# Four graph layers on one core: ScalarE puts the attention mask into the bank that the turned scores are added to, and value products take two heads' columns

## The edit

ScalarE copies the transposed mask (float32, 128 x 512) from SBUF into the T bank before each turned tile; the turned matmul then adds to what lies in the bank, and the mask matmul is gone. The copy for tile t + 2 stands in ScalarE's order right behind the exponential of tile t. Two matmuls ahead of the loop write the two T banks once. Value products take the columns of two neighbouring heads, 66 in place of 33, and VectorE reads the half that belongs to the head.

```diff
+            def seed(g, t):
+                wait(act, exp_done, g, t - 2)
+                act.copy(ps[:, T + t % 2], f(mask_t[:, t % C])).then_inc(seeded.sem, 1)
...
             def start():
...
+                act.wait_ge(primed, 1)
+                seed(0, 0)
+                seed(0, 1)
...
             def slot(g, t, inside):
                 if inside(t):
                     exponent(g, t)
+                if inside(t + 2):
+                    seed(g, t + 2)
...
-                    bank = ps[:, O + m % 2, 0:C * (DH + 1)].rearrange("p (c d) -> p c d", c=C)
+                    bank = ps[:, O + m % 2, 0:2 * C * (DH + 1)].rearrange("p (c two d) -> p c two d", c=C, two=2)
+                    bank = bank[:, :, h - min(h, HEADS - 2)]
...
-                wait(pe, exp_done, g, t - 2)
+                wait(pe, seeded, g, t)
                 j, h = m // HEADS % BODY, m % HEADS
                 pe.matmul(ps[:, T + t % 2], stack[:, j, h, 1, c * P:(c + 1) * P], stack[:, j, h, 0],
-                          start=True, stop=False)
-                pe.matmul(ps[:, T + t % 2], ident_r[:], mask_t[:, c], start=False, stop=True).then_inc(t_ready.sem, 1)
+                          start=False, stop=True, skip_group_check=True).then_inc(t_ready.sem, 1)
...
+                two = min(h, HEADS - 2)
                 for c in range(C):
-                    last = pe.matmul(ps[:, O + m % 2, q * (DH + 1):(q + 1) * (DH + 1)],
-                                     prob[:, m % 4, c, q * P:(q + 1) * P], v_w[:, j, c, h],
+                    last = pe.matmul(ps[:, O + m % 2, 2 * q * (DH + 1):2 * (q + 1) * (DH + 1)],
+                                     prob[:, m % 4, c, q * P:(q + 1) * P],
+                                     v_w[:, j, c, two:two + 2].rearrange("p h d -> p (h d)"),
                                      start=c == 0, stop=c == C - 1)
...
             def start():
...
                 pe.wait_ge(identity, 1)
+                for bank in range(T, T + 2):
+                    last = pe.matmul(ps[:, bank], ident_r[:], mask_t[:, 0], start=True, stop=True)
+                last.then_inc(primed, 1)
```

More of the change, by code:

```diff
@@ L1546, in self_attention @@
         stacked = [count(f"stacked{m}", 16 * 3) for m in range(BHD)]
-        s_ready, masked_done, t_ready, exp_done = (count(n, BT) for n in ("s_ready", "masked_done", "t_ready", "exp_done"))
+        s_ready, masked_done, seeded, t_ready, exp_done = (count(n, BT) for n in (
+            "s_ready", "masked_done", "seeded", "t_ready", "exp_done"))
         low_hi, low_lo, row_ready, row_done, o_ready, rec_done, o_done = (count(n, BHD) for n in (
             "low_hi", "low_lo", "row_ready", "row_done", "o_ready", "rec_done", "o_done"))
-        filled, identity, stored = sem("t_filled"), sem("t_identity"), sem("t_stored")
+        filled, identity, primed, stored = sem("t_filled"), sem("t_identity"), sem("t_primed"), sem("t_stored")
         BODIES = BATCH // BODY
@@ L1678, in start @@
             def start():
-                credit(act, exp_done, xt_hi, qk_hi, v_done, row_done)
+                credit(act, exp_done, seeded, xt_hi, qk_hi, v_done, row_done)
                 act.copy(ident_r[:], ident[:]).then_inc(identity, 1)
+                act.wait_ge(primed, 1)
+                seed(0, 0)
+                seed(0, 1)
                 turned_x(0, 0)
```

## The program it belongs to

```python
def _L3_gnn_ref(h, W, adj):
    qkv = (h @ W).reshape(Bn, Nn, 3, H, HEAD_DIM).transpose(2, 0, 3, 1, 4)
    q, k, v = (qkv[0], qkv[1], qkv[2])
    mask = jnp.where(adj == 0, -jnp.inf, 0.0)
    scores = jnp.einsum('bhid,bhjd->bhij', q, k) / np.sqrt(HEAD_DIM) + mask
    attn = jax.nn.softmax(scores, axis=-1)
    out = jnp.einsum('bhij,bhjd->bhid', attn, v)
    return out.transpose(0, 2, 1, 3).reshape(Bn, Nn, OUT_DIM)
...
x = _layernorm(x + _L3_gnn_ref(x, L3_gnn_W, adj), axis=-1)
```

## Where the time went without the edit

| | before |
|---|---|
| median of 3 runs | 1560.01 us (1558.0 to 1561.21) |
| profiled execution, its own time | 1561.45 us |
| span of its profile | 1559.7 us |
| TensorE busy, whole span | 1394.7 us (89%) |
| VectorE busy | 893.7 us (57%) |
| ScalarE busy | 579.9 us (37%) |
| GpSimd busy | 284.6 us (18%) |
| granted TensorE clock, mean | 0.939 |

### One profiled run, no edit

The page is one execution under the profiler, slowest core; times in us unless marked ns, Lnnn a source line. Parts: engine busy times, 40 slices in busy tenths (PEclk is TensorE's granted clock), DMA queues, the critical chain, the costliest instruction groups (busy, mean ns, idle before and its releaser), DMA issues. The chain is left out here.

```text
span 1559.7 us, 25850 instructions
## 1 busy us (share of the span) xinstructions
PE 1394.7 (89%) x8157; PEld 1236.1 (79%) x8157; DVE 893.7 (57%) x2585; ACT 579.9 (37%) x1079; POOL 284.6 (18%) x334
## 2 busy tenths in 40 slices
PE   5799999995979979979988387778999999999997
PEld 3688888894858959959968376666999999999997
DVE  6723433434466766766767754874555565555553
ACT  2211112020255355455466133213444444444442
POOL 0044243313010120120100321451111111211001
PEclk9899999998799989989989588779999999999998
DMA  6010000001000000000000300004222232222210
GB/s 173 0 32 24 7 20 13 13 0 64 23 1 1 1 0 0 0 0 0 0 1 1 103 1 0 1 0 102 57 60 58 57 69 62 57 64 61 66 35 14
DMA packets 39353, 48.45 MB, mean 31 GB/s; under 512 B 5494, under 2 KB 23420, under 8 KB 39036
## 3 DMA queue, kind: packets, MB, share of 16 engines
q1 hardware_dynamic: 39292, 47.69, 12.2%
HBM read 18.31 MB, written 4.19 MB: 14 GB/s over the span
## 5 line engine op out<-in xcount | busy, mean ns | idle before, releaser
L1823 PEld LDWEIGHTS t_banks<-t_v,t_prob 128*128 128x128 f32 x2048 | 269.8, 193 | 21.9
L1710 DVE CUSTOM_DVE_ANT_0 t_masked<-t_banks,t_mask 128x512 f32<-128x512 f32 x256 | 176.2, 690 | 136.5 <-PE t_banks L1793 136.5
L1823 PE MATMUL t_banks<-t_v,t_prob 128*128 128x33 f32 x2048 | 250.8, 267 | 0.0
L1649 ACT ACTIVATE t_prob<-t_banks 128x512 f32<-128x512 f32 x256 | 153.1, 598 | 187.1 <-PE t_banks L1812 186.9
L876 ACT ACTIVATE d_gates<-d_banks,d_gate_bias 128x256 f32<-128x256 f32 (+2 forms) x312 | 158.7, 566 | 26.1 <-PE d_banks L98 22.3
L96 PE MATMUL d_banks<-d_h_split,d_wih_split 128*128 128x256 f32 (+2 forms) x312 | 105.4, 338 | 23.3 <-DVE d_h_split L927 18.6
L1810 PE MATMUL t_banks<-t_stack 98*128 98x512 f32 x256 | 116.9, 457 | 0.3 <-ACT t_stack L1676 0.3
L134 POOL TENSOR_SCALAR ln_var_eps<-ln_mean_var 128x4 f32<-128x4 f32 x48 | 13.0, 271 | 512.6 <-DVE ln_mean_var L126 512.6
L97 PE MATMUL d_banks<-d_h_split,d_wih_split 128*128 128x256 f32 (+2 forms) x312 | 103.4, 332 | 0.0
L98 PE MATMUL d_banks<-d_h_split,d_wih_split 128*128 128x256 f32 (+2 forms) x312 | 103.4, 331 | 0.0
L1793 PE MATMUL t_banks<-t_stack 96*128 96x512 f32 x256 | 101.4, 398 | 0.0
(11 more groups left out here) (351 smaller groups left out, 3386.7 us busy)
## 6 DMA issues: line engine op xcount, KB each, us to landing
t_stack<-t_qk SPq DMA_DIRECT2D x192, 128.0 KB, 2.4
x_all<-in_x SPq DMA_DIRECT2D x16, 256.0 KB, 5.4
xt<-in_xT SPq DMA_DIRECT2D x16, 256.0 KB, 2.7
out<-x_all SPq DMA_DIRECT2D x16, 256.0 KB, 2.3
s_adjt<-in_adjT SPq DMA_DIRECT2D x1, 1024.0 KB, 5.7
s_adj<-in_adj SPq DMA_DIRECT2D x1, 1024.0 KB, 7.9
d_at<-in_adjT SPq DMA_DIRECT2D x1, 1024.0 KB, 5.2
d_wih<-in_WihT SPq DMA_DIRECT2D x1, 1024.0 KB, 5.2
```

The costliest lines, as they stand in the source:

```text
L1649: act.activation(prob[:, m % 4, c], ps[:, T + t % 2], ACT.Exp, scale=-1.0).then_inc(exp_done.sem, 1)
L1710: dve.tensor_tensor_reduce(masked[:, t % 2], ps[:, S + t % 2], mask[:, c], 1.0, -BIG, ALU.add, ALU.min, low[:, m % 4, c:c + 1]).then_inc(m ...
L1823: last = pe.matmul(ps[:, O + m % 2, q * (DH + 1):(q + 1) * (DH + 1)], prob[:, m % 4, c, q * P:(q + 1) * P], v_w[:, j, c, h], start=c == 0, ...
```

## Measured

Faster: a run takes 1.3% less time than it did.

| | before | after |
|---|---|---|
| median | 1558.27 us (5 runs, 1552.61 to 1561.21) | 1537.89 us (5 runs, 1536.22 to 1560.83) |
| ratio | | 0.9866, 95% interval 0.985 to 0.9882 |
| granted TensorE clock, mean of an execution | 0.939 (profiled) | 0.915 to 0.921 in the four usual runs |

The kernel is 1.3% faster, about 20 us, where 36 us were forecast. The ratio leaves out the slowest execution of the changed kernel, 1560.83 us, and the first profile is of that one.

A forecast was written before the change was run, and what follows sets the result against it. TensorE was taken to bound the last layer: about 60 us of mask matmuls removed, 20 to 25 us given back by wider products, 2 us of waits, net 35 to 40 us saved. Forecast 1524 us, range 1503 to 1542.

The forecast's parts named there:

- TensorE sets the pace, and what leaves it shortens the layer: Last layer: TensorE is busy 100 us of 100; removing 256 mask matmuls of 0.23 us saves about 60 us.
- 33 more columns cost 10 to 12 ns per product, 20 to 25 us in all: Value products on TensorE: each goes from 0.100 to about 0.11 us, 2048 times, giving back 20 to 25 us.
- ScalarE's copies stay off the path, 2 us of waits in all: Last layer: a 0.60 us copy per tile keeps ScalarE below TensorE; few waits, in slots without projections, 2 us in all.
- The clock should hold, as the wider products about make up for the mask columns: TensorE's clock: it holds because TensorE stays occupied and wider products about replace the lost mask columns; no time was charged.
- The lost mask columns are made up by the wider products in the steady stream: Value products on TensorE: their added columns about make up for the lost mask columns, one reason given for the clock holding.
- The strongest way to a slower kernel: Value products priced by columns, 0.140 us each: 80 us more against 60 saved, 1580 us; chance of slower 0.07.

## Afterwards

### Why the prediction was right, and with two errors that offset each other

Forecast were 1524 us, measured are 1537.89. The gain comes from the mask matmuls that left TensorE, 58 us; the main cause of the time that was measured is that 36.5 us of it went in one stretch at half clock at the start of the layer.

**TensorE sets the pace, and what leaves it shortens the layer: right.** The forecast took off 60 us for 256 mask matmuls of 0.23 us. At full clock a batch of the last layer went from 30.0 to 26.35 us, 58 us for 16 batches, with TensorE busy 100 us of 100 before and after.

**33 more columns cost 10 to 12 ns per product, 20 to 25 us in all: wrong, they cost nothing that can be measured.** Products of 66 columns put alone into the kernel before gave 1559.14 us, ratio 0.9998 (0.9982 to 1.0014), and in the trace eight of their matmuls take 0.81 us where eight of 33 columns took 0.80 to 0.81. The step that failed was to take a 256-column float32r matmul (0.11 us with a new weight; its neighbours in the trace lie 0.11 to 0.13 us apart) as the price of a 66-column float32 one. That row gave only an upper bound, and 33 columns at 0.100 us, close to it with an eighth of the columns, left open whether 33 more would show at all. The Trainium skill, page "TensorE: Matmul & The Clock Gate", section "Back-to-back issue gap", says that the spacing in a stream of weight loads and matmuls is set by both operations together. The trace agrees in that the spacing is 0.10 to 0.13 us from 33 to 256 columns, each with a new 128 x 128 weight, so the columns alone do not set it; it does not split it between the two.

**ScalarE's copies stay off the path, 2 us of waits in all: right in its size, but that the clock could fall among them was not in it.** The forecast had ScalarE busy for 78 us of 92 in the steady stream; it is busy 86.9 us of 100, and TensorE has no idle time there. TensorE's waits for ScalarE come to about 1.6 us in the whole layer, all of them in the first slots: 1.13 us before the fifth turned tile and 0.42 us for the mask copy of the next.

**The clock should hold, as the wider products about make up for the mask columns: wrong at the start of the layer, and this is the main cause of the time that was measured.** The first five slots of the layer (one slot per tile) have no value products yet, so there nothing replaces the mask matmul, and TensorE did not stay occupied: it waited 1.13 us. Half a microsecond behind that wait, at 1080.3 us, the clock fell to 1.2 GHz and stayed there until 1159 us, with TensorE busy. A batch takes 49.5 us in that state against 26.35, so the 78 us at half clock cost 36.5 us: 1560 - 58 + 36.5 = 1538.5 us, measured 1537.89. With twelve unused matmuls put into the first slots the clock stayed at 2.4 GHz for the whole layer and the kernel took 1503.55 us (ratio 0.9639). With the same twelve in a row some 26 us behind the fall it came back at their end, and the kernel took 1516.8 us.

**The lost mask columns are made up by the wider products in the steady stream: right, and it is what makes the change a gain.** With the mask on ScalarE and products of 33 columns the clock fell in the first slots and never came back: 1858.67 us, 19% slower than before. With the twelve unused matmuls in the first slots as well it held until 1107 us and then fell while TensorE was busy without a gap: 1835.38 us. The wider products do no needed work; what they buy is the clock.

**The strongest way to a slower kernel was named wrongly.** It was a higher price of the wide products, 0.140 us each, at 1580 us; no row gave that price, and they cost 0.101 us. The real danger was the clock: where it does not come back the kernel takes some 1840 to 1860 us, and how late it comes back moves the changed kernel from 1536 to 1561 us.

**That the range of 1503 to 1542 us held the time is in part luck:** 20 to 25 us too much for the products stood against 36 us too little for the clock. The mechanism of the forecast alone, without its price for the products, gives 1560 - 58 = 1502 us; the kernel with the filled first slots shows 1503.55, some 3 us of it for the twelve matmuls.

The Trainium skill, page "TensorE: Matmul & The Clock Gate", section "Why this matters for your kernels", lays a fall of the clock to idle gaps of TensorE and its return to keeping the engine busy. The runs here go further. The clock fell behind a wait of 1.13 us, then stayed at half for 78 us with TensorE busy in all but the first of the windows, and narrow products lost the clock without a gap. Where page and measurement differ, the measurement decides: a full busy row of TensorE was not enough here.

What stays open: in the first slots the change did two things at once, it took away the mask matmuls and it made TensorE wait 1.13 us. The filling undid both, and no run tells which of the two lets the clock fall there. A copy order that makes TensorE wait less, with nothing added to it, would tell. Nor does a run show why the clock comes back in one batch and not in the one before, behind the same five 512-column matmuls.

### What to carry to other kernels

A matmul moved off TensorE takes its columns out of the stream as well as its time, so look for the places where nothing stands in for it, above all the first slots of a pipeline; here twelve unused wide matmuls there (3 us) were worth 34 us. After any change that lightens TensorE, read the granted clock in windows of a few us beside the busy time: 100% busy at clock 0.50 looks like a full engine in the busy row. Where matmuls with a new weight each are already spaced evenly whatever their width, more columns can be free, and a measurement of that one edit alone settles it.

### What the runs showed of the hardware that was not expected

- The half-clock state can last although TensorE is never idle: 78 us in one execution, 130 us in another, and to the end of the layer with narrow products (over 700 us in windows that all show 0.50).
- Each of the two matmuls of a float32 product of 128 x 128 by 66 columns took 0.101 us from start to start at full clock, as with 33 columns; at half clock eight of them took 1.57 us (1082.05 to 1083.62 in the changed kernel), 0.196 us each.
- A burst of twelve 512-column matmuls in a row, 4.9 us long, brought the clock back by its end, after 26 us in which the ordinary slots had not.
- The clock fell with no idle time before it, over 27 us into a gapless stretch at full clock, in slots of two 512-column matmuls and eight matmuls of 33 columns; with 66 columns in their place it held for the rest of the layer.
